# The rotated rows of a chunk are requested later: at item 3 of the step that uses them

**Profiler page.** How to read it: one execution, slowest core, us unless ns; L and a number is a source line. 1 busy time by engine, 2 the same in 40 slices (tenths; PEclk the granted TensorE clock), 3 DMA queues, 4 the chain that set the end, 5 groups by cost and what they waited for, 6 DMA issues and landing times.

```text
span 3163.3 us, 34929 instructions
## 1 busy us (share of the span) xinstructions
PE 2570.1 (81%) x8424; PEld 1622.1 (51%) x8424; DVE 2187.2 (69%) x1943; ACT 1407.8 (45%) x1571; POOL 2131.0 (67%) x1332
## 2 busy tenths in 40 slices
PE   0687887798788788788788878779778788878889
PEld 0454554455555455455555555455455555555555
DVE  0577677677677677668668667767767767766872
ACT  1353444444344354444445344444434445444444
POOL 6576676676776776677677667667667677665560
PEclk9898899898898898899899889889889889889899
DMA  3776776676676676676677677677667667667650
GB/s 87 168 161 139 154 169 141 144 174 144 142 171 145 140 170 147 143 165 153 140 162 158 139 155 164 140 149 168 143 142 172 141 149 171 144 144 165 159 129 0
DMA packets 154033, 466.03 MB, mean 147 GB/s; under 512 B 44920, under 2 KB 59384, under 8 KB 146301
## 3 DMA queue, kind: packets, MB, share of 16 engines
q1 hardware_dynamic: 119334, 348.33, 47.2%
q10 hardware_dynamic: 14632, 111.63, 17.6%
q0 software_dynamic: 19968, 5.15, 1.8%
HBM read 455.13 MB, written 9.84 MB: 147 GB/s over the span
## 4 chain that ended last, share of the span: by engine, by line
DMA 41%; DVE 25%; issue 12%; PE 8%; SPq 8%; DVEq 1%; ACT 0%; POOL 0%; ACTq 0%; POOLq 0%
DMA x0rep<-x0rows 41%; DVE prod L576 8%; SPq L366 7%; DVE lo L319 7%; DVE prod L556 6%; DVE ps_v L576 4%; PE ps_z L779 3%; PE ps_z L791 2%; PE ps_z L818 2%; DVEq L575 0%; DVEq L290 0%; PE maps L889 0%; PE ps_v L889 0%; PE ps_z L907 0%; PE ps_z L870 0%
## 5 line engine op out<-in xcount | busy, mean ns | idle before, releaser
L319 POOL TENSOR_TENSOR lo<-prod,hi 128x1024 fp32r<-128x1024 f32 x576 | 1375.0, 2389 | 824.6 <-ACT hi L676 777.7
L576 DVE TENSOR_TENSOR prod<-x0rep,maps 128x1024 f32<-128x1024 f32 x896 | 1066.5, 1214 | 754.0 <-DMA x0rep<-x0rows 740.3
L791 PE MATMUL ps_z<-lo,w_hi 128*128 128x512 f32 x1920 | 787.9, 499 | 451.2 <-DVE lo L319 415.7
L676 ACT ACTIVATE hi<-prod 128x1024 fp32r<-128x1024 f32 x576 | 609.4, 1058 | 1157.8 <-DVE prod L576 1141.9
L779 PE MATMUL ps_z<-prod,w_sb 128*128 128x512 f32 (+1 forms) x2176 | 1106.4, 642 | 14.9 <-DVE prod L556 14.9
L818 PE MATMUL ps_z<-hi,w_lo 128*128 128x512 f32 x1920 | 827.1, 431 | 64.9 <-ACT hi L676 63.2
L818 PE MATMUL ps_z<-hi,w_hi 128*128 128x512 f32 x1920 | 764.0, 398 | 0.0
L791 PEld LDWEIGHTS ps_z<-lo,w_hi 128*128 128x128 f32 x1920 | 376.0, 202 | 730.3 <-DVE lo L319 449.9
L447 POOL DMA_INDIRECT emb<-tbl,ids_sb x624 | 598.6, 959 | 125.8 <-issue 89.5
L779 PEld LDWEIGHTS ps_z<-prod,w_sb 128*128 128x128 f32 (+1 forms) x2176 | 449.7, 207 | 407.8 <-issue 350.0
L676 ACT ACTIVATE hi<-ps_v 128x1024 fp32r<-128x1024 f32 x384 | 393.1, 1024 | 337.0 <-DVE ps_v L576 322.5
(11 more groups left out here) (54 smaller groups left out, 399.6 us busy)
## 6 DMA issues: line engine op xcount, KB each, us to landing
x0rep<-x0rows SPq DMA_DIRECT2D x1280, 256.0 KB, 5.6
x0rot<-x0rows ACTq DMA_DIRECT2D x186, 546.0 KB
emb<-tbl,ids_sb POOLq DMA_INDIRECT x624, 7.0
x0rows<-x0stack ACTq DMA_DIRECT2D x62, 78.0 KB
x0rows<-x0stack ACTq DMA_DIRECT2D x62, 42.0 KB
x0rep<-w_split SPq DMA_DIRECT2D x1, 1920.0 KB, 8.0
logits<-logit SPq DMA_DIRECT2D x15, 128.0 KB, 20.3
x0rep<-logits SPq DMA_DIRECT2D x1, 1920.0 KB, 7.8
```

The source lines that it names most:

```text
L319: op(lo[:, split_slot(q, c, k, LOS), :, :], product_of(q, c, k), hi[:, split_slot(q, c, k, HIS), :, :].bitcast(F32), ALU.subtract).then_in ...
L576: nc.vector.tensor_tensor(out, pair(parity, j), twice(maps), ALU.mult) \
L676: nc.scalar.activation(hi[:, split_slot(q, c, k, HIS), :, :], product_of(q, c, k), ACT.Copy).then_inc(s_hi, 1)
L791: last = nc.tensor.matmul(z[:, :], w_hi[:, row, i, :], lo[:, lo_slot, i, :], start=False, stop=j == I1 - 1 and i == 1)
```

**Timings so far.**

| | before |
|---|---|
| time, median of 3 runs | 3149.96 us (3137.16 to 3150.29) |
| profiled execution: time, span | 3165.39 us, 3163.3 us |
| TensorE busy (matmul) | 2570.1 us (81%), 8424 matmuls |
| VectorE busy | 2187.2 us (69%) |
| GpSimd busy | 2131.0 us (67%) |
| ScalarE busy | 1407.8 us (45%) |
| mean granted TensorE clock | 0.908 |
| VectorE, line 576, waits for `x0rep` | 740.3 us, 123 times, longest 11.4 us |
| VectorE, line 556, waits for `x0rot` | 62.9 us, 3 times, longest 46.1 us |
| bytes moved | 466.03 MB, 147 GB/s mean |

**Computes.**

```python
e = jnp.stack([tbl_0[ids[:, 0]], ..., tbl_38[ids[:, 38]]], axis=1)      # 2048 x 39 x 16
x0 = xk = e
for idx, (W, b) in enumerate([(w0, b0), (w1, b1), (w2, b2)]):           # W: 39 x 39 (or 64) x 128
    z = jnp.einsum('bhd,bkd,hks->bsd', x0, xk, W) + b[None, :, None]
    z = jax.nn.relu(z)
    if idx != 2:
        xk = z[:, :64, :]
        direct.append(z[:, 64:, :])
    else:
        direct.append(z)
z = jnp.sum(jnp.concatenate(direct, axis=1), axis=-1)
h = jnp.concatenate([z, dense_ctx], axis=1)
h = jnp.maximum(h @ W_top1 + b_top1, 0.0)
h = jnp.maximum(h @ W_top2 + b_top2, 0.0)
y = h @ W_top3
```

**Modification.**

`ROT_PLACE` goes from 23 to 3, and the condition changes with it: the request for the rotated rows of chunk c + 1 stands after item 3 of step c in ScalarE's program, where before the request for chunk c + 2 stood after item 23 of step c. For a given chunk it is four items later. The same three transfers go out on the same queue, 62 times as before.

```diff
--- before.py
+++ after.py
@@ -57,7 +57,7 @@
 SPREAD_PLACE = 6
 TRANSPOSE_PLACE = 13
 STACK_PLACE = 18
-ROT_PLACE = 23
+ROT_PLACE = 3
 DIRECT1_PLACE = 2
 RELU2_PLACE = 1
 MAPS1_PLACE = 5
@@ -694,8 +694,8 @@
                     if k == place(items, STACK_PLACE) and ahead:
                         stack_copy(c + 2)
                         store_rows(act, c + 2, q % 2)
-                    if k == place(items, ROT_PLACE) and ahead:
-                        rotations(act, c + 2, q % 2)
+                    if k == ROT_PLACE and more and not first:
+                        rotations(act, c + 1, (q + 1) % 2)
                     if k == head + DIRECT1_PLACE:
                         relu_direct(ps_z1, 1, 0, q % 2, s_direct1)
                     if k == head + RELU2_PLACE and not first:
```

**Predicted.** VectorE's 13.2 us stall for late pairs, slowed by early rotated rows, was taken to bound each step of about 47 us. A 38.5 us step saves 8.5 us in 60 steps, 510 us off 3150: 2640 us, range 2480 to 2850 us.

**Effect.** New time over old: 0.8209, so faster.

| | before | after |
|---|---|---|
| time, median of 4 runs | 3150.12 us (3137.16 to 3150.76) | 2583.96 us (2578.42 to 2586.71) |
| ratio to before | | 0.8209 (95% interval 0.8183 to 0.8234) |
| span of the profiled execution | 3163.3 us | 2582.8 us |
| VectorE busy | 2187.2 us | 2189.5 us |
| VectorE waits for the pairs (`x0rep`) | 740.3 us | 68.6 us |

The page of the changed kernel: busy time by engine, the granted clock and the DMA engines in 40 slices, and three of the costliest groups (operation, count, busy time and mean ns, then the idle time before them and its cause).

The account below looks back on a forecast made before the run.

Parts of the forecast that it names:

- The stall at the pairs: VectorE's items 5 and 6 wait 4.41 and 8.75 us for replicated pairs, 13.2 us a step; after the change, pairs arrive about 1552 to 1554 us.
- the forecast's time scale: Trace times of one step before the change: pairs sent from 1535.45 us, rotated rows from 1544.35 us, item 12 at 1575.08 us.
- The stall at the rotated rows: At VectorE's item 12, wanted at 1562.5 us, rows arrive about 1561 to 1564 us, leaving a stall of 0 to 3 us.
- The length of a step: About 47 us before; 34 to 37 us without most stalls, taken as 38.5 us, so 8.5 us less in 60 steps.
- a loss between engines: Allowance for close limits per step (DMA 33 us, VectorE 34, TensorE about 35, GpSimd 33 plus issue), raising the step to 38.5 us.
- TensorE as the next limit: TensorE needs about 35 us a step at full clock, one of several limits close to the predicted step.
- The way to a slower kernel: Rows miss item 12 by more than 13.2 us, as ScalarE's item 3 trails TensorE; 15 us there gives 3270 us; slower 0.04.
- the forecast's 230 GB/s: Rate of the pairs' queue q1, from 5.53 MB in 48.6% of 49 us; at it the pairs alone need 16 us.

**Why the prediction was right.**

**Main cause.** In the kernel before, 1.68 MB of rotated rows (`x0rot`), not needed until item 12 of a step, were requested on a second queue while the last replicated pairs (`x0rep`), needed at items 5 and 6, were still moving. VectorE stalled 11.8 us on average in each step of 46.9 us. The changed kernel requests the rows when the pairs are nearly in. VectorE's waits for pairs fall from 740.3 to 68.6 us, those for the rotated rows rise from 62.9 to 155.5 us, and the difference, 579.1 us, is nearly the whole fall of the span (580.5 us). That the bytes were the cause, not the place in ScalarE's program, is shown by fetching one seventh of the rows at the old place: with that the kernel took 2548 us. That the order of service decides, not the time of the request, is shown by requesting all the rows at the old time but behind the pairs on one queue: with that it took 2623 us.

**The stall at the pairs (predicted: gone).** Right but for 1.0 us a step (54.4 us over 55.8 steps in the middle of the run). Put on the forecast's time scale, with item 5 free to run at 1551.5 us, the last pair is in by 1553.7 us; 1552 to 1554 us was predicted.

**The stall at the rotated rows (predicted: 0 to 3 us a step).** Right, 84.9 us over the same steps, 1.5 us a step. On the same time scale the rows are in by 1563.6 us, where 1561 to 1564 us was predicted. Two small errors met here: the request left 0.8 us ahead of item 5 (1535.66 against 1536.49 us), where it was reckoned to leave with it, and the rows needed 12.9 us from request to use, a little more than the 9.5 to 12.5 us reckoned. The forecast also had VectorE want the last pair at 1553.5 us, where its own row gives 1552.7 us (item 5 at 1551.5 us and its 1.2 us).

**The length of a step (predicted: 34 to 37 us from the stalls, then 38.5 us with a loss between engines).** It is 37.7 us, so the time is 2584 us, 56 us under the forecast 2640 us and well inside 2480 to 2850 us. The way to it had two errors that partly cancel. The forecast took the stall of one step, 13.2 us, for every step; the mean was 11.8 us, which makes its 34 to 37 us 1.4 us too low. The loss of 1.5 us or more on top came from no row, and no such loss arose: 46.9 us less 11.8 us, plus 1.0 us and 1.5 us, is 37.6 us. VectorE's idle time beside the DMA waits is about 1.3 us a step before and after. That the two errors nearly made up for each other is luck; the mechanism is not.

**TensorE as the next limit (predicted: about 35 us a step at full clock).** It is busy 36.5 us of the 37.7 us (97%) at full granted clock, and nearly all its idle time is a wait for GpSimd's remainders (64.3 us in the middle of the run). It is nearer than forecast: with only one seventh of the rotated rows fetched at the new place, a step took 36.6 us with TensorE busy 99% of it. Little more can be had from these transfers.

**The way to a slower kernel (predicted: the rows miss item 12 by more than 13 us).** It did not happen, but the edge is near. With the request moved on from item 3 to item 8, a step waited 9.7 us on average at item 12 and the time was 3080 us, against 3157 us for the kernel before at its side.

**What the prediction did not see.** It said that the rotated rows take bandwidth from the pairs, and not how two queues share it. The sum of the bytes does not explain the delay: at the forecast's 230 GB/s both loads together (5.35 MB from 1535.45 us) would be in by about 1559 us, an estimate, but VectorE got the last pair at 1565.9 us. And the same bytes at the same place and time, cut into pieces of 2 KB instead of 14 KB, took 2619 us instead of 3152 us. The pairs' pieces are 4 KB. With large pieces beside them, the pairs got 0.21 of the 0.71 MB that both queues moved from 1550 to 1554 us, and their last transfers took 18.9 us to land; with small pieces they got 0.53 of 0.84 MB in the same microseconds, and those transfers took 10.4 us. In both cases the rows' first packets moved between 1548 and 1550 us, so a later start is not the reason. The loss before was a collision of two queues in which the one needed later had the larger pieces, and either a later request (566 us less), one common queue (534 us) or smaller pieces (533 us) removes it. The Trainium skill, page "DMA: Bandwidth & Descriptors", section "Queues, rings and completion order", says that each engine takes turns between its queues packet by packet and drains a whole packet before it switches. The runs with 14 KB and 2 KB pieces agree in direction; what six transfers in place of three do beside the size is not separated, and where such a packet of several descriptors ends is not seen in the trace.

**The clock.** The mean granted TensorE clock rose from 0.908 to 0.996. It followed from the stalls: TensorE had run dry, and the granted clock stood at 0.50, its lower level of 1.2 GHz, as work came back (1564 to 1572.5 us in the kernel before). TensorE's busy time fell from 2570.1 us to 2418.5 us with it, but that explains little of the change in time: VectorE's waits for transfers account for all but 1.4 us of the change in the span, and the waits of VectorE that TensorE ended were 24.7 us before and 47.1 us after.

**What to carry to other kernels.**

When a load that is needed soon and one that is needed late leave on different queues, look at when each is needed and how large its contiguous pieces are: put the late one behind the other (later, or on the same queue), or cut its pieces to be no larger. Reckon the latest possible request from the time between request and use in the trace; here item 3 was early enough but for 1.5 us a step, item 8 cost each step 8 us more, and no place between was tried. Take a stall from its mean over all steps, not from one step. When one engine's busy time is the same in two traces, sum its waits by what ended them and hold the change against the change of the span: what is left over is the room for any other cause.

**What the runs showed that was not expected.**

- **Pieces decide who gets the engines.** Two queues that share the 16 engines do not share bytes evenly: 14 KB pieces beside 4 KB pieces left the latter a quarter of the bytes, and cutting each of the three transfers in two, with pieces of 2 KB, took 533 us off at the same place and queue.
- **The packets of a transfer over 39 partitions count as if 13 of the 16 engines carried it.** In the kernel before, q10 (ScalarE's queue, with the rotated rows) has 236 packets from 1533 to 1582 us, one step. That is 80 for storing 39 and 21 rows (39 + 13 + 21 + 7) and 156 for three times 39 rows of rotations (3 x 39 + 3 x 13): one packet for each row, and a rest that fits one small packet for each of 13 (or 7) engines. The small pieces confirm it: six transfers have 3 x 39 x 7 + 6 x 13 = 897 packets by this count, 741 more than 156, and 62 x 741 = 45942 is the measured difference between the two kernels (60574 - 14632); with 16 engines it would be 62 x 750 = 46500. The Trainium skill, page "DMA: Bandwidth & Descriptors", section "Why a DMA increments its semaphore by 16 and not by 1", gives the number of engines as the largest number up to 16 that divides the slowest dimension of both sides, 13 for 39 rows; by that rule, these counts agree. While the rotated rows move alone (changed kernel, 1540 to 1544 us), they take 76.0% of the 16 engines' time at 186 GB/s, and the pairs reach 248 GB/s at 104.2% (1530 to 1536 us). These shares are no proof of the 13, since they rise above 100%. A split into 16 shares was not tried.
- **The request is not the start.** Before, the rows are requested from 1544.35 us, and q10 has no packet yet between 1545 and 1548 us; the pairs' queue has 102.9% of the engines' time there. In the changed kernel the request is made at 1535.66 us, and q10 has packets from between 1536 and 1537 us on, with no pair left to request. Why the first case takes longer was not tried.
